# The head of a thresholded graph layer: x turned by VectorE and the projection on four strips of array rows

### What does this kernel compute?

```python
def _L0_gnn_ref(h, adj, simlar, W_proj, b_proj, W_gcn, b_gcn):     # h = x, simlar = adj
    sim = jnp.tanh(adj * simlar)
    filt = sim * (adj > 0).astype(sim.dtype)
    vals, idx = jax.lax.top_k(filt, T)                              # T = 350
    ...                                                             # new_adj keeps these of each row
    h2 = jnp.tanh(h @ W_proj + b_proj)
    feat = jax.nn.relu(new_adj @ (h2 @ W_gcn) + b_gcn)
    return feat
x = _layernorm(x + _L0_gnn_ref(x, adj, adj, ...), axis=-1)
```

### Which lines change?

`x` is loaded as 16 transfers in which each partition takes four neighbouring rows (2 KB) at a time. DVE turns it in 32x32 blocks, a quarter of `x` per operation, so that each 32-row strip of `x_t` holds other rows of `x`. PE projects each quarter with 16 matmuls of 32 array rows, four sums over `b` side by side in four banks; `W_proj` is loaded once for each strip. The 64 PE transposes and 16 ACT copies are gone. `g` goes through three banks, and PE alternates `project(w)` and `make_g(w - 1)`. POOL begins to load `adj` when the first quarter of `x` has landed. `HEAD` is 3 in place of 2: DVE alone squares chunks 0 to 2, and `turn(k)` for these stands before the next chunk's square. `filter(0)` moves behind the last copy of `g`. On PE, `multiply(0)` stands ahead of the first `fold_slot`.

```diff
-PRE_BEHIND, G_BEHIND = 2, 7
-HEAD = 2
-FIRST_TANH = 19
+HEAD = 3
+G_BANKS = 3
...
-        x_t = (feat, y_sb, o_sb, x_sb)
+        x_t = t_tiles[:, T_RING - 2, :].rearrange("p (s b n) -> p s b n", s=2, b=4)
+        wp_sb = y_sb[:, :].rearrange("p (b e) -> p b e", b=4)
...
+            for w in range(WIDES):
+                rows = x[w * WIDE:(w + 1) * WIDE, :].rearrange("(p a t) d -> a p t d", a=4, t=TILES)
+                for a in range(4):
+                    sp.dma_start(x_all[:, w, a * TILES:(a + 1) * TILES, :], rows[a]).then_inc(x_wide_loaded[w], 16)
...
+            def turn_x(w):
+                dve.wait_ge(x_wide_loaded[w], 64)
+                if w >= 2:
+                    dve.wait_ge(pre_ready, 4 * (w - 1))
+                V.transpose(x_t[:, w % 2, :, :].rearrange("p b (r t) -> p t b r", t=4 * TILES),
+                            x_all[:, w, :, :].rearrange("p t (b c) -> p t b c", c=32)).then_inc(x_turned, 1)
...
+            for w in range(WIDES):
+                turn_x(w)
+            dve.wait_ge(consts_loaded, 64)
+            V.tensor_copy(fold_bf[:, :], fold_sb[:, :]).then_inc(fold_ready, 1)
             for k in range(ALL):
                 g, c = divmod(k, CHUNKS)
                 square(k)
-                if k < HEAD - 1:
+                if k < HEAD:
                     turn(k)
-                    dve.wait_ge(consts_loaded, 64)
-                    V.tensor_copy(fold_bf[:, :], fold_sb[:, :]).then_inc(fold_ready, 1)
-                elif k >= HEAD:
+                elif k > HEAD:
                     turn(k - 1)
...
+            act.dma_start(bp_sb[:, :], b_proj.rearrange("(d a) -> d a", a=1)).then_inc(proj_loaded, 16)
+            for q in range(4):
+                act.dma_start(wp_sb[32 * q:32 * q + 32, :, :], w_proj.rearrange("(b c) e -> c b e", c=32))\
+                    .then_inc(proj_loaded, 16)
...
+            tanh_h2(0)
+            for w in range(1, WIDES):
+                tanh_h2(w)
+                copy_g(w - 1)
+            copy_g(WIDES - 1)
+            for k in range(HEAD - 1):
                 filter(k)
...
-                if k > HEAD:
+                if k >= HEAD:
                     filter(k - 1)
-                if k % 2 == 0 and 0 < k <= LAST:
+                if k % 2 == 0 and HEAD < k <= LAST:
                     count_folded(k // 2 - 1)
+                if k == HEAD:
+                    count_folded(0)
...
+            def project(w):
+                pe.wait_ge(x_turned, w + 1)
+                if w == 0:
+                    pe.wait_ge(proj_loaded, 80)
+                else:
+                    pe.wait_ge(h2_ready, 4 * w)
+                for b in range(4):
+                    for q in range(4):
+                        rows = slice(32 * q, 32 * q + 32)
+                        ins = T.matmul(work[:, q, :], wp_sb[rows, b, :], x_t[rows, w % 2, b, :],
+                                       start=(b == 0), stop=(b == 3))
+                        if b == 3:
+                            ins.then_inc(pre_ready, 1)
...
+            project(0)
+            for w in range(1, WIDES):
+                project(w)
+                make_g(w - 1)
+            make_g(WIDES - 1)
...
-            pe.wait_ge(fold_ready, 1)
             for k in range(ALL):
                 g, c = divmod(k, CHUNKS)
+                if k == 1:
+                    multiply(0)
+                    pe.wait_ge(fold_ready, 1)
                 if k % 2 == 1 and k < LAST:
                     fold_slot(k // 2)
-                if 1 <= k < CHUNKS:
+                if 2 <= k < CHUNKS:
                     multiply(k - 1)
...
-                if n < 2:
-                    pool.wait_ge(x_wide_loaded[n + 1], 16)
+                if n == 0:
+                    pool.wait_ge(x_wide_loaded[0], 64)
```

More of the change, by code:

```diff
@@ L72, in build @@
         fold_bf = sb("fold_bf", [D, FOLDS], BF16)
-        wp_sb = sb("wp_sb", [D, D])
         wg_sb = sb("wg_sb", [D, D])
@@ L98, in build @@
         work = ctx.enter_context(nc.psum_tensor("work", [D, 6, GROUP], F32))
+        g_banks = (acc[:, 1, :], work[:, 4, :], work[:, 5, :])
         eye_loaded = sem("eye_loaded")
-        weights_loaded = sem("weights_loaded")
+        proj_loaded = sem("proj_loaded")
+        gcn_loaded = sem("gcn_loaded")
         consts_loaded = sem("consts_loaded")
[L104 to L107, removed]
+        x_wide_loaded = [sem(f"x_wide_loaded{w}") for w in range(WIDES)]
+        x_turned = sem("x_turned")
         pre_ready = sem("pre_ready")
@@ L256, in _ @@
                 sp.dma_start(dst, src).then_inc(consts_loaded, 16)
-            sp.wait_ge(pre_ready, X_STEPS)
             for g in range(GROUPS):
@@ L326, in turn @@
                 dve.wait_ge(used, k + 1)
+                if k == T_RING - 2:
+                    dve.wait_ge(pre_ready, X_STEPS)
                 if k == T_RING - 1:
@@ L378, in _ @@
             S = nc.scalar
+            act.dma_start(bp_sb[:, :], b_proj.rearrange("(d a) -> d a", a=1)).then_inc(proj_loaded, 16)
+            for q in range(4):
+                act.dma_start(wp_sb[32 * q:32 * q + 32, :, :], w_proj.rearrange("(b c) e -> c b e", c=32))\
+                    .then_inc(proj_loaded, 16)
+            act.dma_start(wg_sb[:, :], w_gcn).then_inc(gcn_loaded, 16)
             act.dma_start(eye_sb[:, :], eye).then_inc(eye_loaded, 16)
-            for dst, src in ((wp_sb[:, :], w_proj), (bp_sb[:, :], b_proj.rearrange("(d a) -> d a", a=1)),
-                             (wg_sb[:, :], w_gcn)):
-                act.dma_start(dst, src).then_inc(weights_loaded, 16)
             act.sem_inc(f_counted, 4)
@@ L417, in _, with tanh_h2, copy_g @@
             g_flat = g_sb[:, :, :, :].rearrange("p c b d -> p (c b d)")
[L418 to L432, removed]
+            def tanh_h2(w):
+                if w == 0:
+                    act.wait_ge(proj_loaded, 80)
+                if w >= 2:
+                    act.wait_ge(g_ready, 4 * (w - 1))
+                for q in range(4):
+                    act.wait_ge(pre_ready, 4 * w + q + 1)
+                    S.activation(h2_t[:, w % 2, :, q, :], work[:, q, :].rearrange("p (m r) -> p m r", r=32),
                                  ACT.Tanh, bias=bp_sb[:, :]).then_inc(h2_ready, 1)
-                m = s - G_BEHIND
-                if m >= 0:
+            def copy_g(w):
+                for m in range(4 * w, 4 * w + 4):
                     act.wait_ge(g_ready, m + 1)
[L437 to L440, removed]
+                    S.activation(g_flat[:, m * GROUP:(m + 1) * GROUP], g_banks[m % G_BANKS], ACT.Copy).then_inc(g_copied, 1)
+            tanh_h2(0)
[4 more added lines that the diff above has]
+            for k in range(HEAD - 1):
                 filter(k)
@@ L478, in _ @@
             pe.sem_inc(feat_turned, 1)
[L479 to L506, removed]
@@ L507, in _, with make_g @@
+            def make_g(w):
+                if w == 0:
+                    pe.wait_ge(gcn_loaded, 16)
+                pe.wait_ge(h2_ready, 4 * w + 4)
+                for n in range(4):
+                    m = 4 * w + n
+                    if m >= G_BANKS:
+                        pe.wait_ge(g_copied, m - G_BANKS + 1)
                     for b in range(TILES):
                         rows = h2_t[:, w % 2, n * TILES + b, :, :].rearrange("p q r -> p (q r)")
-                        ins = T.matmul(acc[:, m % 2, b * D:(b + 1) * D], rows, wg_sb[:, :], start=True, stop=True)
+                        ins = T.matmul(g_banks[m % G_BANKS][:, b * D:(b + 1) * D], rows, wg_sb[:, :],
+                                       start=True, stop=True)
@@ L510, in _ @@
                     ins.then_inc(g_ready, 1)
-            pe.wait_ge(consts_loaded, 64)
+            project(0)
[3 more added lines that the diff above has]
+            make_g(WIDES - 1)
+            pe.wait_ge(eye_loaded, 16)
             pe.wait_ge(g_copied, X_STEPS)
```

### Where does the old version spend its time?

The page is one execution under the profiler, slowest core; times in us unless marked ns, Lnnn a source line. Parts: engine busy times, 40 slices in busy tenths (PEclk is TensorE's granted clock), DMA queues, the critical chain, the costliest instruction groups (busy, mean ns, idle before and its releaser), DMA issues.

```text
span 1027.2 us, 9104 instructions
## 1 busy us (share of the span) xinstructions
PE 1002.7 (98%) x3301; PEld 442.8 (43%) x3301; DVE 928.4 (90%) x458; ACT 928.8 (90%) x482; POOL 809.9 (79%) x1075
## 2 busy tenths in 40 slices
PE   7899999999999999999999999999999999999995
PEld 5644344444444444444444444444444444444432
DVE  0789999898999989899999989999898999989992
ACT  5699998989899898989989898998989899899993
POOL 3767988899898889989887897888798788878301
PEclk9899999999999999999999999999999999999998
DMA  9978988979799897979988897988889798888601
GB/s 275 347 253 299 321 299 272 304 261 324 254 318 308 271 303 264 320 253 315 308 273 291 278 319 247 316 285 288 292 271 311 257 320 287 281 293 288 209 1 32
DMA packets 169247, 282.57 MB, mean 275 GB/s; under 512 B 83056, under 2 KB 102128, under 8 KB 169200
## 3 DMA queue, kind: packets, MB, share of 16 engines
q0 software_dynamic: 147456, 269.03, 78.2%
q1 hardware_dynamic: 21168, 12.73, 4.3%
q10 hardware_dynamic: 576, 0.20, 0.1%
HBM read 277.17 MB, written 4.19 MB: 274 GB/s over the span
## 4 chain that ended last, share of the span: by engine, by line
PE 85%; DVE 7%; issue 3%; DMA 2%; ACT 1%; POOL 1%; SPq 0%; POOLq 0%
PE acc L533 79%; PE work L522 6%; DVE t_tiles L329 4%; DVE a_tiles L320 3%; DMA g_sb<-in_x 1%; POOL a_tiles L623 1%; DMA a_tiles<-in_adj 1%; ACT t_tiles L409 1%; PE acc L541 1%; ACT a_tiles L387 0%; DVE a_tiles L322 0%; SPq L249 0%; DVE stats L299 0%; DVE y_sb L294 0%; SPq L252 0%
## 5 line engine op out<-in xcount | busy, mean ns | idle before, releaser
L533 PE MATMUL acc<-t_tiles,g_sb 128*128 128x512 f32 x2048 | 897.0, 596 | 2.7 <-ACT t_tiles L409 2.6
L623 POOL DMA_DIRECT2D a_tiles<-in_adj x1024 | 748.5, 739 | 157.9 <-DVE t_tiles L329 89.3
L329 DVE STREAM_TRANSPOSE t_tiles<-a_tiles 128x4096 f32<-128x4096 f32 x128 | 568.1, 4438 | 42.8 <-ACT a_tiles L387 42.7
L533 PEld LDWEIGHTS acc<-t_tiles,g_sb 128*128 128x128 f32 x2048 | 384.2, 190 | 492.5 <-issue 483.2
L409 ACT ACTIVATE t_tiles<-t_tiles 128x4096 f32<-128x4096 f32 x128 | 461.9, 3608 | 62.3 <-DVE t_tiles L329 61.7
L387 ACT ACTIVATE a_tiles<-a_tiles 128x4096 f32<-128x4096 f32 x105 | 378.7, 3607 | 0.0
L322 DVE TENSOR_SCALAR a_tiles<-a_tiles 128x4096 f32<-128x4096 f32 x105 | 237.1, 2258 | 0.0
L320 DVE SCALAR_TENSOR_TENSOR a_tiles<-a_tiles 128x4096 f32<-128x4096 f32 x23 | 100.9, 4385 | 32.7 <-DMA a_tiles<-in_adj 32.7
L522 PE MATMUL work<-a_tiles,fold_bf 128*32 128x512 bf16 x960 | 66.2, 394 | 2.7 <-issue 2.7
L601 POOL TENSOR_TENSOR o_sb<-y_sb,mean 128x512 f32<-128x512 f32 x15 | 29.4, 1961 | 39.1 <-DVE var_eps L314 38.8
L522 PEld LDWEIGHTS work<-a_tiles,fold_bf 128*32 128x32 bf16 x960 | 20.0, 95 | 54.1 <-issue 39.2
(11 more groups left out here) (45 smaller groups left out, 110.6 us busy)
## 6 DMA issues: line engine op xcount, KB each, us to landing
a_tiles<-in_adj POOLq DMA_DIRECT2D x1024, 256.0 KB, 4.8
x_sb<-in_x SPq DMA_DIRECT2D x16, 256.0 KB, 3.0
out_dram<-o_sb SPq DMA_DIRECT2D x16, 256.0 KB, 2.6
g_sb<-in_x SPq DMA_DIRECT2D x4, 256.0 KB, 4.9
eye_sb<-in_eye ACTq DMA_DIRECT2D x1, 64.0 KB, 3.4
wp_sb<-in_L_gnn_W_proj ACTq DMA_DIRECT2D x1, 64.0 KB, 4.0
wg_sb<-in_L_gnn_W_gcn ACTq DMA_DIRECT2D x1, 64.0 KB, 5.5
same_row_sb<-in_same_row SPq DMA_DIRECT2D x1, 64.0 KB, 3.1
```

The costliest lines, as they stand in the source:

```text
L329: V.transpose(t_tiles[:, k % T_RING, :].rearrange("p (b i r) -> p i b r", i=STRIPS, r=32), a_chunk(k).rearrange("p i (b r) -> p i b r", r= ...
L533: ins = T.matmul(acc[:, g % 2, :], g_sb[:, c, b, :], t_tiles[:, k % T_RING, b * GROUP:(b + 1) * GROUP], start=(c == 0 and b == 0), stop=(c ...
L623: pool.dma_start(a_tiles[32 * q + j:32 * q + 32:4, n % A_RING, :, :], strips[j::4, :, at:at + RUN]).then_inc(a_loaded[n % A_RING], 16)
```

### What were the times without the change?

| | before |
|---|---|
| Time, median of 3 (lowest to highest) | 1028.83 us (1028.29 to 1029.08) |
| Profiled execution: its own time, its span | 1029.0 us, 1027.2 us |
| Busy share of PE, DVE, ACT, POOL | 98%, 90%, 90%, 79% |
| PE busy in 45 to 50 us, granted clock | 3.12 us, 0.61 |
| PE busy in 50 to 55 us, granted clock | 5.00 us, 0.71 |
| PE busy in 70 to 100 us and in 100 to 500 us | 30.00 us and 398.08 us, clock 1.00 |
| DMA rate in 5 to 15 us (mostly `x`) | 291 and 292 GB/s |
| DMA rate in 25 to 45 us (mostly `adj`) | 341 to 356 GB/s |

### Did it help?

Change in run time: +0.81%.

| | before | after |
|---|---|---|
| Time, median (lowest to highest) | 1028.95 us (1028.29 to 1029.77) | 1037.18 us (1036.36 to 1039.48) |
| Ratio to before, 95% interval | | 1.0081 [1.0068, 1.0094] |
| Profiled execution: its own time, its span | 1029.0 us, 1027.2 us | 1036.65 us, 1034.9 us |
| multiply(0) begins | 50.76 us | 54.01 us |
| multiply(2) begins | 67.93 us | 72.86 us |

A forecast was written before the change was run, and what follows sets the result against it. The prediction took PE to bound the body from 70 us on. Slot 0 gains 3.7 us and 1.3 are given back, so the stream starts 2.3 us earlier, near 65.7 us: 1026.5 us, between 1022.5 and 1033.

The forecast's parts named there:

- the strips overlap: PE's projections: the four 32-row strips overlap, so a quarter's 16 take 3.5 us, against 14 us if they don't.
- the supply of chunk 2: From slot 0 through DVE and ACT: chunk 2 ready at about 65.5 us, 36.5 us after landing, where it was 35.2.
- when PE's head ends: PE's head: 31.5 us of work from about 9 us; with gaps g complete near 43 us, filter(0) over near 47.
- the clock ahead of multiply(2): PE ahead of multiply(2): it could start by 63 us, or by 66 if the clock falls while PE waits.
- The prediction's ways to a longer time: PE's projections: strips don't overlap, 1060 us; overlap only in part, 5.5 us a quarter, 1031 us. Slower by over 0.2%: chance 0.23.
- the stream: PE's unbroken multiplies begin with multiply(2), near 65.7 us, 2.3 us earlier; the end moves only by that.
- The 3.7 us forecast for the earlier slot 0: First slot of adj on DMA: lands near 29 us, not 32.7, gaining 3.7 us, of which 1.3 are given back.
- the early load: DMA at the head: x, slot 0, weights and a little of slot 1, about 9 MB at 345 GB/s, land near 29 us.

### Why was the prediction wrong?

The prediction was 1026.5 us, 2.3 us faster; the kernel took 1037.18 us, 8.2 us slower.

**The main cause.** PE begins the body later, at lower clock, and holds up the next load of `adj`. The tanh of chunk 0 now stands behind all copies of `g`, so PE idles 4.3 us, starts multiply(0) at 54.01 us instead of 50.76, and runs it at half clock at first, in 9.8 us instead of 7.1. The first fold stands behind it, and only that fold lets slot 3 be loaded: 65.15 us instead of 53.21. DVE then waits 8.3 us for the slot, PE idles 3.1 us at 110 us where it had idled 1.9, and the clock falls once more, 1.7 us. With the fold alone moved back ahead of multiply(0) the changed kernel took 1029.45 us, with the tanh alone moved into idle time of ACT 1031.56 us, with both 1028.56 us, where before took 1028.56 us in the same comparison. The two single edits take back 7.7 and 5.6 us of 8.2, so they overlap: each makes the load of slot 3 start sooner. How the 7.7 us divide is not shown in full, since the one profiled execution of that edit was 3.1 us over its median.

**Right: the strips overlap.** The prediction took 3.5 us for the 16 projections of a quarter of `x`, a fourth of 14 us, with the column strips of `fold_slot` as the sign that strips overlap. At full clock they took 3.71 us; one after the other, at the 0.88 us of a full matmul, they would take an estimated 14.0 us. The Trainium skill, TensorEngine Tiling (Array Packing), Theoretical Speedup, gives up to 4x for a dimension of at most 32; the trace agrees, with 14.0 / 3.71 = 3.8.

**Right: the supply of chunk 2.** The forecast had it ready at about 65.5 us, and its tanh ended at 66.46 us (62.86 + 3.60). But it wasn't what multiply(2) waited for: PE came to it at 72.86 us.

**Wrong, and the step that failed: when PE's head ends.** The prediction had 31.5 us of work from about 9 us on, `g` complete near 43 us and filter(0) over near 47. They were 50.37 and 53.87 us; in the kernel before `g` had been complete at 48.83 us, so the new head did not even end sooner. Against 9 + 31.5 us the difference is 9.9 us, of which the forecast had allowed 2.5 as gaps. The first projection started at 11.6 us, since the turn of a quarter took 3.6 us and the first quarter of `x` had landed at 7.9 (+2.6). The four projections took 18.4 us on the chain and not 14.0 (+4.4), most of it because each of the first two took 5.4 us, the second in part at a granted clock of 0.50. The second waited until 20.95 us for the tanh of the first, because the four sums share one set of banks (3.9 us idle behind the first projection, 1.28 us of it a table load of ACT that had stood at 2.97 us before and now stood at 17.09). The profile puts PE's wait at 20.95 down to DVE's turn, which ended at 20.86; this was the turn of the third quarter, and the projection needed the second, turned at 15.19. What ended last for it was the tanh, at 20.81. The 64 matmuls of `make_g` took 15.9 us and not 17.5 (-1.6), and the last copy of `g` ended 0.6 us behind them. From 53.87 us on, two multiplies and two folds take 16 us at full clock and the low clock 2.7 more, which gives an estimated 72.6 us for multiply(2). It began at 72.86, where the forecast had 65.7.

**Wrong: multiply(0), the fold and slot 3 were left out.** The sum allowed up to 3 us for the clock ahead of multiply(2), which is about what it cost (2.7). It had no term for the new order of fold and multiply(0), and didn't follow the load that the fold lets go. Behind multiply(2) another 2.9 us were lost in this way, 1.2 of waiting and 1.7 of clock. The prediction's ways to a longer time were only those in which strips don't overlap. Put alone into the kernel before, the order gave 1028.76 us: it set PE back by 1.55 us, which a wait near 107 us took up. It costs when slot 3 comes too late for DVE. With the tanh early and the fold still behind multiply(0), the load of slot 3 began at 59.68 us and DVE was ready for it at 74.84; with the order alone in the kernel before it began at 57.90 and DVE came to it at 77.28.

**Wrong: the stream did not begin at multiply(2).** The prediction let the end move with multiply(2) since PE was busy 398.08 of 400 us from 100 us on. The missing 1.92 us were one wait at the fold of slot 4, at 105 to 107 us, for the square of chunk 9 by ACT, which ended at 106.93 us. So even a head that ends sooner is held there: with both edits PE was 0.8 us ahead up to that point, and the end came 1.0 us sooner in the profile and not at all in the medians. DVE began on slot 0 at 30.42 us there and at 32.73 before, so of 2.3 us gained at slot 0 only 1.0 reached that square. The 3.7 us forecast for the earlier slot 0 could not have come through whole; the forecast itself gave 1.3 of them back.

**Near in time, but worth nothing: the early load.** Slot 0 was used from 30.59 us, 1.6 us behind the forecast of 29. But with the load begun about as late as before the change (14.88 us) the changed kernel took 1038.3 us, within the interval of the change itself: in its profiled execution DVE was held by its last turn of `x`.

### What carries over to other kernels?

An operation moved within one engine's program moves everything that it releases: follow each semaphore that it raises to the loads behind it, with the new time, before you count the move as free. When an engine seems busy without a break, look up the few microseconds that are missing: such a wait is the gate at which an earlier start is lost, and it also takes up a small delay ahead of it, as here 1.4 of 1.55 us. Idle time of PE just ahead of a long run of matmuls can cost twice, here 4.3 us of waiting and 2.7 us of clock, and an operation in another engine's idle time, here one tanh, can close it.

### What did the runs show of the hardware?

- Four strips of 32 array rows, each summing into a bank of its own, ran 16 float32 matmuls of 32x512 in 3.71 us, 0.23 us each, where a full one costs 0.88 us.
- DVE turned 128x2048 float32 in 3.62 us, 1.77 ns a column, when it wrote with a stride of 64 bytes, and 128x4096 in 4.44 us, 1.08 ns a column, when it wrote blocks of 32 in a row. The Trainium skill, SBUF — State Buffer, Door 1: The DMA port swizzle, says that each access that goes on to another 16-byte line pays a penalty; the two figures go that way, but no run here isolates the stride.
- PE's clock fell from 2.4 to 1.2 GHz after idle times of 4.3, 3.1, 2.4 and (in two runs) 2.3 us, and not after 1.9 and 1.7 us. The loss behind it was 2.7 to 2.8 us after the idle times of 4.3 and of 2.4 us, and 1.6 to 1.7 us after the others. The profile of the kernel after shows a granted clock of 1.00 for the first projection, which took as long (5.41 us) as the second, for which it shows 0.50 in part. The first began with matmuls of 1056 ns each and ended with matmuls of 588 ns, the two durations found in the second as well, so it probably ran at the lower clock at first.
